# A graph-attention layer on one core: GpSimd makes the last head's score at tiles 0, 1 and 3 of a group instead of 1, 2 and 3

## The chip, the core and the metric

The kernel runs on one core of a Trainium2 chip. The metric is the device time of one execution in microseconds (us), the median of several runs. Engines: TensorE (PE; its weight loads are PEld), VectorE (DVE), ScalarE (ACT), GpSimd (POOL) and SyncE (SP, here only a DMA queue).

## The reference, cut to what matters

N = 8192 nodes, 256 features, H = 4 heads of D = 64. `adj` is a random 0/1 matrix of 8192 x 8192.

```python
support = (inputs @ weight).reshape(-1, H, D).transpose(1, 0, 2)
f1 = einsum('hnd,hd->hn', support, weight_u)[:, None, :]
f2 = einsum('hnd,hd->hn', support, weight_v)[:, :, None]
masked = leaky_relu(f1 + f2, 0.2) * adj_mat
mask = masked != 0
e = where(mask, exp(masked - rowmax), 0)
attn = e / e.sum(axis=2)
out = einsum('hnm,hmd->hnd', attn, support)          # then heads side by side
out = out + bias + inputs @ proj_w.T + proj_b
result = layernorm(inputs + out)
```

## The kernel before, in words

exp(leaky_relu(f1 + f2)) is factored, so that the score of one tile and one head is only `max(r, q) * adjacency`: `r` holds a value for each query node, broadcast to all partitions, `q` one for each key node.

**Tiling.** The query nodes are cut into CH = 8 chunks of 1024 (index c), the key nodes into MT = 64 tiles of 128 (index s). S = c*64 + s numbers the tiles. Four tiles (I = 4) make a group, since one fp32 word of the transposed adjacency holds the fp8 values of four tiles; a chunk has 16 groups, the program 128. Ahead of the chunks lies a stage that makes support (`W`), its projections and the residual part, and writes the latter to DRAM.

**A group's start, "the turn".** At the tile with S % 4 == 2, after that tile's numerators and the mask sums of the tile before, PE turns the adjacency of the next group (`turn_adj`, 8 transposes, L764). It first waits until VectorE has made all its scores of the present group (`e_ready`), because VectorE reads the adjacency words straight from the PSUM banks that the turn writes. Then ACT copies the words to SBUF (`adjT`, L373, two copies), VectorE starts its 13 scores of the next group once both copies are done, and POOL issues the two adjacency loads (L286) for a later group into the buffers that the turn has freed.

**Scores.** A score is one tile and one head, 128 x 1024 fp32, and goes into a slot of `e`. VectorE makes it with one instruction (L717, `r` from SBUF, words from PSUM) and has ED = 7 slots in turn. POOL can't read PSUM and needs two: the maximum (`last_max`, L322) and the product with `adjT` (`last_score`, L332); it has EP = 4 slots in turn. `POOL_TILES = (1, 2, 3)` names the tiles of a group whose last head (head 3) is POOL's; VectorE makes the rest, four scores at tile 0 and three at each other. The tables `made`, `place` and `made_last` are built from it, and every wait on a score is computed from them.

**Slots come free** when PE has used the score (`e_used`) and its second reader is through. The last head of an even tile has a mask, made by ACT (`mask_ready`). That of an odd tile has none; its sums are made by `denominators` (L855), once per group after the numerators of tile 3 (`e_used_last`). POOL's wait in `last_max` follows this:

```python
before = made_last[i - EP]
pool.wait_ge(e_used, before * H + LAST + 1)
if before % 2:
    pool.wait_ge(e_used_last, before // I + 1)
else:
    pool.wait_ge(mask_ready, mask_count(before, LAST))
```

**POOL's order** in a group: the product of its first tile (after `adjT_ready`), maximum and product of the second and the third, the maximum of the next group's first tile, the two loads. `add_Y`, a DMA that adds the residual rows to `z` (L304), comes at s = 32 and 36 of each chunk but the first.

**PE's order** per tile: numerators (32 matmuls, L839, eight for each head in the order of the heads), at tile 3 the denominators (8, L855), the mask sums of the tile before (L872, L877), at tile 2 the turn, at some tiles a turn back of the results of the chunk before (L895). At s = 1 of the first chunk it also waits for `parts_ready`, the end of VectorE's `weights()` (L580 to L605), which follows VectorE's seventh score.

**ACT's order** per tile: in chunk 0 the scaling of one tile of W (L411), at tile 3 the copies to `adjT`, the masks (L424: 4 at even tiles, 3 at odd ones), then work of the chunk before. A tile's masks wait for the mask sums of two tiles back.

**VectorE** also finishes the chunk before between its scores: 16 small denominator steps from s = 5, 8 row statistics from s = 39 (L679), L683 at s = 47 and 48, L687 at s = 51, and `shift` (L691, output `nmr`, 128 x 8, two inputs in SBUF) at s = 52, right behind the first score of that group.

Of the kernel before, what the change touches and what calls it, by code (L numbers as in the profile page):

```python
# [8 lines left out]
def build(nc, x, adj, weight, weight_u, weight_v, bias, proj_w, proj_b, out):  # L9
# [27 lines left out]
    I = UM // P  # L37
    GC = MT // I
    LAST = H - 1
    POOL_TILES = (1, 2, 3)  # L40
    ED = 7
    EP = 4
    EB = ED + EP
# [15 lines left out]
    with ctx:  # L59
# [157 lines left out]
        DEN_STEPS = 16  # L217
        NP = len(POOL_TILES)
        made = [(S, h) for S in range(CH * MT) for h in range(H) if h < LAST or S % I not in POOL_TILES]
        place = {k: i for i, k in enumerate(made)}  # L220
        made_last = [S for S in range(CH * MT) if S % I in POOL_TILES]
        place_last = {S: i for i, S in enumerate(made_last)}
# [57 lines left out]
        def _(pool):  # L280
# [25 lines left out]
            def last_max(i):  # L306
# [3 lines left out]
                if i == 0:  # L310
                    pool.wait_ge(r0_ready, H)
                    pool.wait_ge(q_ready, H)
                if c and s < I and S % I == POOL_TILES[0]:
                    pool.wait_ge(r_loaded[c % 2], ((c + 1) // 2) * 16)
# [10 lines left out]
            def last_score(i):  # L325

                S = made_last[i]
                G = S // I
                if S % I == POOL_TILES[0]:
                    pool.wait_ge(adjT_ready, 2 * G + 2)  # L330
# [10 lines left out]
            for c in range(CH):  # L341
                for s in range(MT):
                    S = c * MT + s
                    if S % I in POOL_TILES:
                        i = place_last[S]
# [607 lines left out]
```

## Time and profile before

| | |
|---|---|
| median of 3 runs | 2568.58 us (2568.53 to 2571.73) |
| profiled execution | 2571.06 us |
| its span, first to last instruction | 2569.3 us |
| busy share PE, POOL, ACT, DVE | 96%, 87%, 86%, 83% |
| chain that ended last | PE 72%, DVE 10%, ACT 10%, issue 7%, DMA 1% |
| granted TensorE clock, mean | 0.993 |
| DVE L717, scores | 1664 instructions, 1273 ns each |
| POOL L322 and L332 | 384 each, 2861 and 2417 ns |

The profiled execution lies 2.48 us above the median, 1.76 us of it outside the span. Times in rows are microseconds from the start of the span. The main stage starts at 160 us. A turn is seen as a row of L764 with 8 matmuls, so the distance of two such rows is the period of a group.

### The profile page before, as it was taken

What the parts mean: (1) busy time and instruction counts of PE and PEld (TensorE: products, weight loads), DVE (VectorE), ACT (ScalarE), POOL (GpSimd) and SP (SyncE); (2) the same over time, 40 slices, a digit from 0 to 9 for tenths busy, and PEclk for the clock granted to TensorE, in tenths of its full rate; (3) what the DMA queues carried; (4) which work ended last, traced back from release to release, by engine and by line L of the source; (5) the groups of instructions that cost most, each with busy time, mean ns of one, the idle gap of its engine ahead of it and who ended that gap; (6) DMA issues with size and microseconds to landing.
All of it is one profiled execution on the core that took longest, in us unless ns stands there. A gap on an engine that the chain in (4) does not pass through costs nothing.

```text
span 2569.3 us, 57267 instructions
## 1 busy us (share of the span) xinstructions
PE 2468.9 (96%) x23910; PEld 1098.9 (43%) x23910; DVE 2123.3 (83%) x2092; ACT 2220.5 (86%) x2790; POOL 2235.9 (87%) x1064
## 2 busy tenths in 40 slices
PE   7978999999999999999999999999999999999996
PEld 6842222344444444444434444444444444344432
DVE  3367777888888889898988888888898889898886
ACT  1259999999899998989889998989889998999885
POOL 1048888899999999999999999999999999999994
PEclk9989999999999999999999999999999999999998
DMA  5333333534344444443535353534444434343531
GB/s 136 134 76 26 26 26 29 63 26 41 36 51 59 34 42 34 75 34 26 51 42 67 26 50 27 79 30 34 43 42 67 34 34 42 42 34 26 50 34 42
DMA packets 149730, 120.20 MB, mean 47 GB/s; under 512 B 5344, under 2 KB 137696, under 8 KB 149472
## 3 DMA queue, kind: packets, MB, share of 16 engines
q0 software_dynamic: 139776, 83.90, 36.5%
q1 hardware_dynamic: 9696, 32.64, 3.9%
q8 instruction: 188, 3.08, 0.5%
q14 instruction: 70, 0.57, 0.1%
HBM read 300.94 MB, written 16.91 MB: 124 GB/s over the span
## 4 chain that ended last, share of the span: by engine, by line
PE 72%; DVE 10%; ACT 10%; issue 7%; DMA 1%; SPq 0%; DVEq 0%; POOL 0%; ACTq 0%; POOLq 0%
PE psum L839 50%; DVE e L717 9%; ACT mask L424 8%; PE psum L872 5%; PE psum L764 4%; PE psum L855 4%; PE psum L877 2%; PE psum L794 2%; PE psum L800 2%; ACT W L411 1%; PE psum L771 1%; PE psum L895 1%; DMA sumT<-in_L_gnn_proj_b 0%; ACT adjT L373 0%; DMA z<-y_rows 0%
## 5 line engine op out<-in xcount | busy, mean ns | idle before, releaser
L717 DVE SCALAR_TENSOR_TENSOR e<-r,q,psum 128x1024 f32<-128x1024 f32 x1664 | 2009.3, 1273 | 330.5 <-ACT adjT L373 327.5
L424 ACT ACTIVATE mask<-e,negq 128x1024 uint8<-128x1024 f32 x1792 | 1908.6, 1143 | 173.2 <-PE psum L877 173.2
L839 PE MATMUL psum<-e,W 128*32 128x512 f32 x16384 | 1951.0, 594 | 39.3 <-ACT W L411 26.7
L322 POOL TENSOR_SCALAR e<-r,q 128x1024 f32<-128x1024 f32 x384 | 1098.5, 2861 | 105.8 <-PE psum L855 95.4
L839 PEld LDWEIGHTS psum<-e,W 128*32 128x32 f32 x16384 | 681.2, 110 | 938.6 <-issue 508.8
L332 POOL TENSOR_TENSOR e<-e,adjT 128x1024 f32<-128x1024 f32 x384 | 928.2, 2417 | 27.6 <-ACT adjT L373 3.8
L872 PE MATMUL psum<-mask,wM 128*8 128x512 bf16 (+1 forms) x3584 | 395.3, 379 | 0.0
L872 PEld LDWEIGHTS psum<-mask,wM 128*8 128x8 bf16 (+1 forms) x3584 | 140.7, 88 | 268.5 <-issue 154.6
L286 POOL DMA_DIRECT2D adj<-in_adj x256 | 199.9, 781 | 39.3 <-PE psum L764 33.2
L877 PE MATMUL psum<-adjT,wA 128*30 128x512 fp8e4 x1024 | 204.0, 395 | 0.0
L373 ACT COPY adjT<-psum 128x512 f32<-128x512 f32 x256 | 136.8, 586 | 32.9 <-PE psum L764 30.7
L764 PE MATMUL psum<-ident,adj 128*128 128x128 f32 x1024 | 139.9, 280 | 19.4 <-DVE e L717 18.6
L764 PEld LDWEIGHTS psum<-ident,adj 128*128 128x128 f32 x1024 | 109.7, 140 | 77.4 <-DVE e L717 49.0
L855 PE MATMUL psum<-e,cE 128*2 128x512 f32 x1024 | 133.6, 592 | 0.0
L300 POOL DMA_DIRECT2D y_rows<-e x16 | 8.8, 548 | 122.7 <-DVE e L555 122.7
L380 ACT COPY W<-psum 128x256 f32<-128x256 f32 x64 | 23.8, 373 | 101.6 <-PE psum L794 101.6
L555 DVE TENSOR_TENSOR e<-psum,sumT 128x256 f32<-128x256 f32 x64 | 27.2, 425 | 76.6 <-PE psum L800 76.6
L877 PEld LDWEIGHTS psum<-adjT,wA 128*30 128x30 bf16 x1024 | 52.3, 96 | 44.7 <-issue 3.3
L794 PE MATMUL psum<-z,e 128*128 128x264 f32 x256 | 68.5, 391 | 1.4 <-issue 1.4
L411 ACT ACTIVATE W<-W,C 128x64 f32<-128x64 f32 x256 | 67.2, 334 | 0.0
L800 PE MATMUL psum<-z,e 128*128 128x256 f32 x256 | 66.6, 383 | 0.0
L855 PEld LDWEIGHTS psum<-e,cE 128*2 128x2 f32 x1024 | 26.9, 85 | 79.8 <-issue 79.8
(92 smaller groups left out, 471.1 us busy)
## 6 DMA issues: line engine op xcount, KB each, us to landing
adj<-in_adj POOLq DMA_DIRECT2D x256, 256.0 KB, 7.1
r<-r_rows SPq DMA_DIRECT2D x7, 2048.0 KB, 10.4
e<-in_x SPq DMA_DIRECT2D x16, 512.0 KB, 3.6
y_rows<-e POOLq DMA_DIRECT2D x16, 512.0 KB, 2.9
z<-y_rows POOLq DMA_DIRECT2D x16, 512.0 KB, 10.0
out<-z SPq DMA_DIRECT2D x16, 512.0 KB, 2.6
z<-in_L_gnn_weight SPq DMA_DIRECT2D x1, 256.0 KB, 2.8
sumT<-in_L_gnn_proj_w SPq DMA_DIRECT2D x1, 256.0 KB, 8.5
```

What stands on the lines that cost most here:

```text
L286: pool.dma_start(adj_8[:, u % AB, :, :], adj_v[c, g, a]).then_inc(adj_loaded[u % AB], 16)
L322: nc.gpsimd.tensor_scalar(e[:, e_slot(S, LAST), :], r[:, c % 2, LAST, :], q[:, s, LAST:H], None, ALU.max).then_inc(max_ready, 1)
L332: nc.gpsimd.tensor_tensor(e[:, e_slot(S, LAST), :], e[:, e_slot(S, LAST), :], adjT[:, G % TG, :, S % I], ALU.mult).then_inc(e_ready_last, 1)
L373: nc.scalar.copy(adjT[:, G % TG, a * HB:(a + 1) * HB, :].rearrange("p n b -> p (n b)").bitcast(fp32), psum[:, XB + a, :]).then_inc(adjT_re ...
L424: nc.scalar.activation(mask[:, S % 2 * H + h, :, 1], e[:, e_slot(S, h), :], ACT.Sign, bias=negq[:, s, h:h + 1]).then_inc(mask_ready, 1)
L717: nc.vector.scalar_tensor_tensor(e[:, e_slot(S, h), :], r[:, c % 2, h, :], q[:, s, h:h + 1], words[:, :, s % I], ALU.max, ALU.mult).then_i ...
L764: last = nc.tensor.transpose(psum[:, XB + a, j * P:(j + 1) * P], adj_8[:, u % AB, j, :].bitcast(fp32), ident[:, :])
L794: ins = nc.tensor.matmul(psum[:, j % 2, 0:F + 2 * H], xT[:, g % 2, k, j * P:(j + 1) * P], Bs[:, k, :], start=(k == 0), stop=(k == KT - 1))
L839: ins = nc.tensor.matmul(psum[t * DT:(t + 1) * DT, h, :], W[:, s, h, k * DT:(k + 1) * DT], e[:, e_slot(S, h), a * HB:(a + 1) * HB], start= ...
L855: ins = nc.tensor.matmul(psum[t * DT:t * DT + ER, DBANK, :], cE[:, s // 2, :], e[:, e_slot(c * MT + s, LAST), a * HB:(a + 1) * HB], start= ...
L872: nc.tensor.matmul(psum[t * DT:t * DT + rows, DBANK, :], wM[:, s, h, :] if h < 2 else wM2[:, s, h - 2, :], mask_bf[:, S % 2 * H + h, a * H ...
L877: ins = nc.tensor.matmul(psum[t * DT:t * DT + M2 + AR, DBANK, :], wA[:, s, :], adjT[:, G % TG, a * HB:(a + 1) * HB, s % I], start=False, s ...
```

## The change

```diff
-    POOL_TILES = (1, 2, 3)
+    POOL_TILES = (0, 1, 3)
```

That is the whole diff. POOL still makes three last-head scores of a group (two at odd tiles, one at an even one), VectorE 13, now three at tile 0 and four at tile 2. What moves is shown in three places.

POOL, the order of one group in the steady part of the program (`max_ready` is POOL's own semaphore), before:

```order
L332 TENSOR_TENSOR e<-e,adjT 128x1024 [waits max_ready,adjT_ready]
L322 TENSOR_SCALAR e<-r,q 128x1024 [waits e_used_last,e_used]
L332 TENSOR_TENSOR e<-e,adjT 128x1024 [waits max_ready]
L322 TENSOR_SCALAR e<-r,q 128x1024 [waits mask_ready,e_used]
L332 TENSOR_TENSOR e<-e,adjT 128x1024 [waits max_ready]
L322 TENSOR_SCALAR e<-r,q 128x1024 [waits e_used_last,e_used]
L286 DMA adj_8<-in_adj 128x4x512 [waits adj_turned] x2
```

and with the change:

```order
L332 TENSOR_TENSOR e<-e,adjT 128x1024 [waits max_ready,adjT_ready]
L322 TENSOR_SCALAR e<-r,q 128x1024 [waits mask_ready,e_used]
L332 TENSOR_TENSOR e<-e,adjT 128x1024 [waits max_ready]
L322 TENSOR_SCALAR e<-r,q 128x1024 [waits e_used_last,e_used]
L332 TENSOR_TENSOR e<-e,adjT 128x1024 [waits max_ready]
L322 TENSOR_SCALAR e<-r,q 128x1024 [waits e_used_last,e_used]
L286 DMA adj_8<-in_adj 128x4x512 [waits adj_turned] x2
```

The kinds and their order stay. The products now serve tiles 0, 1 and 3 instead of 1, 2 and 3. The first maximum waited for the denominators of the group that PE is just finishing (slot of its tile 1); now it waits for a mask of that group's tile 0. The slot of tile 1 is taken one maximum later.

POOL at s = 32 of a chunk, the place of `add_Y`, before:

```order
L286 DMA adj_8<-in_adj 128x4x512 [waits adj_turned] x2
L304 DMA z<-y_rows 128x1024 [waits turn_taken]
L332 TENSOR_TENSOR e<-e,adjT 128x1024 [waits max_ready,adjT_ready]
L322 TENSOR_SCALAR e<-r,q 128x1024 [waits e_used_last,e_used]
L332 TENSOR_TENSOR e<-e,adjT 128x1024 [waits max_ready]
```

and with the change:

```order
L286 DMA adj_8<-in_adj 128x4x512 [waits adj_turned] x2
L332 TENSOR_TENSOR e<-e,adjT 128x1024 [waits max_ready,adjT_ready]
L304 DMA z<-y_rows 128x1024 [waits turn_taken]
L322 TENSOR_SCALAR e<-r,q 128x1024 [waits mask_ready,e_used]
L332 TENSOR_TENSOR e<-e,adjT 128x1024 [waits max_ready]
```

The DMA is issued one product later, since tile 0 is now one of POOL's.

VectorE around `shift` at s = 52 (the same rows before and with the change):

```order
L717 SCALAR_TENSOR_TENSOR e<-r,q,psum 128x1024 [waits mask_ready,e_used,adjT_ready]
L691 SCALAR_TENSOR_TENSOR nmr<-mv,rstd 128x8 [waits rstd_ready]
L717 SCALAR_TENSOR_TENSOR e<-r,q,psum 128x1024 [waits mask_ready,e_used] x12
```

The 13 scores of the group keep their count; behind `shift` come now head 1 and 2 of tile 0 and then tile 1, where head 3 of tile 0 stood between them.

## Rows read from the trace of the kernel before

**Rows 1.** The page's busy times (us, share of the span, instructions).

```profile
PE 2468.9 (96%) x23910; PEld 1098.9 (43%) x23910; DVE 2123.3 (83%) x2092; ACT 2220.5 (86%) x2790; POOL 2235.9 (87%) x1064
```

**Rows 2.** The waits: engine, line, releaser: us in total, times, longest.

```profile
POOL e L322 <- PE psum L855: 95.4, 106, 1.6
```

**Rows 3.** Timeline, PE, a group at PE's pace, with `add_Y` (start, us, instruction).

```profile
1529.46 1.09 PE L764 MATMUL psum<-ident,adj 128*128 128x128 f32 x8
...
1539.13 3.80 PE L839 MATMUL psum<-e,W 128*32 128x512 f32 x32
...
1547.39 1.09 PE L764 MATMUL psum<-ident,adj 128*128 128x128 f32 x8
```

**Rows 4.** Timeline, PE, around s = 52; in brackets idle time and releaser.

```profile
1602.75 1.10 PE L764 MATMUL psum<-ident,adj 128*128 128x128 f32 x8
...
1608.54 4.41 PE L839 MATMUL psum<-e,W 128*32 128x512 f32 x32
...
1622.61 1.09 PE L764 MATMUL psum<-ident,adj 128*128 128x128 f32 x8 [0.71 <-DVE e L717]
```

**Rows 5.** Timeline, DVE, the same stretch.

```profile
1604.55 1.28 DVE L717 SCALAR_TENSOR_TENSOR e<-r,q,psum 128x1024 f32<-128x1024 f32 x1 [2.03 <-ACT adjT L373]
1605.75 2.50 DVE L691 SCALAR_TENSOR_TENSOR nmr<-mv,rstd 128x8 f32<-128x8 f32 x1
1608.17 14.38 DVE L717 SCALAR_TENSOR_TENSOR e<-r,q,psum 128x1024 f32<-128x1024 f32 x12
```

**Rows 6.** Timeline, POOL, from the group before to the turn after.

```profile
1590.83 2.84 POOL L322 TENSOR_SCALAR e<-r,q 128x1024 f32<-128x1024 f32 x1 [1.07 <-PE psum L855]
...
1604.25 1.56 POOL L286 DMA_DIRECT2D adj<-in_adj  x2
1605.83 2.39 POOL L332 TENSOR_TENSOR e<-e,adjT 128x1024 f32<-128x1024 f32 x1
1608.48 2.84 POOL L322 TENSOR_SCALAR e<-r,q 128x1024 f32<-128x1024 f32 x1 [0.27 <-PE psum L855]
...
1623.57 1.56 POOL L286 DMA_DIRECT2D adj<-in_adj  x2 [1.64 <-PE psum L764]
```

**Rows 7.** L691 alone, its seven instructions between scores: ns min/median/max.

```profile
L691 DVE SCALAR_TENSOR_TENSOR nmr<-mv,rstd x7: 1667/2197/2501, 726.1 to 2486.3; 128x8 f32<-128x8 f32 x7
```

**Rows 8.** Timeline, turn and POOL's first product at the last s = 52.

```profile
2483.31 1.10 PE L764 MATMUL psum<-ident,adj 128*128 128x128 f32 x8
...
2486.09 2.38 POOL L332 TENSOR_TENSOR e<-e,adjT 128x1024 f32<-128x1024 f32 x1
```

**Rows 9.** Timeline, ACT, the copies behind the turn at 1622.61.

```profile
1623.30 1.07 ACT L373 COPY adjT<-psum 128x512 f32<-128x512 f32 x2 [0.50 <-PE psum L764]
```

**Rows 10.** Timeline, POOL, an `add_Y` of the same chunk.

```profile
1514.27 0.96 POOL L304 DMA_DIRECT2D z<-y_rows  x1
```

**Rows 11.** Timeline of the start, POOL, and one DVE piece of `weights()`.

```profile
164.13 3.32 POOL L322 TENSOR_SCALAR e<-r,q 128x1024 f32<-128x1024 f32 x1 [10.34 <-issue]
...
167.60 2.65 POOL L332 TENSOR_TENSOR e<-e,adjT 128x1024 f32<-128x1024 f32 x1
...
168.24 2.29 DVE L599 TENSOR_TENSOR r<-r,wM 128x256 f32<-128x256 f32 x1
170.24 3.35 POOL L322 TENSOR_SCALAR e<-r,q 128x1024 f32<-128x1024 f32 x1
```

**Rows 12.** Timeline of the start, PE, tiles 0 and 1 of chunk 0.

```profile
159.76 5.34 PE L839 MATMUL psum<-e,W 128*32 128x512 f32 x32 [2.30 <-DVE e L717]
...
173.94 5.11 PE L839 MATMUL psum<-e,W 128*32 128x512 f32 x32 [8.61 <-issue]
```

**Rows 13.** Timeline of the start, ACT, one mask and one scaling of W.

```profile
162.53 1.14 ACT L424 ACTIVATE mask<-e,negq 128x1024 uint8<-128x1024 f32 x1
163.58 1.06 ACT L411 ACTIVATE W<-W,C 128x64 f32<-128x64 f32 x4
```

**Rows 14.** Windows, 60 us of chunk 0: us, PE, PEld, DVE, ACT, POOL, PEclk, DMA share, GB/s.

```profile
240.00:300.00 60.00, 54.75 (x544) 17.47 (x540) 46.56 (x40) 58.61 (x96) 51.53 (x25) 1.00 0.35 28
```

## The prediction, made before the changed kernel ran

> **What bounds the kernel now.** I read the busy times first [rows 1]: PE works through 96% of the span, the other three through 83 to 87%. So PE's own work is the floor, and only what makes PE wait can move the time. The waits come next [rows 2]: POOL waited 95.4 us for the denominators, at the maximum L322; nowhere in that view does PE wait for POOL. Then the distance of two turns in PE's timeline. At PE's own pace it is 1547.39 - 1529.46 = 17.93 us [rows 3]. In chunk 0, where ACT also scales W, ACT is the busiest, 58.61 of 60 us, and PE has 54.75 [rows 14]. Around s = 52 it is 1622.61 - 1602.75 = 19.86 us, and PE stands before the second turn until VectorE is done [rows 4]. There VectorE sets the period: it starts 1.80 us after the turn and ends its 13th score at 1622.55 [rows 5], 0.06 before the next turn. Below, T is the start of the group's turn.
>
> **Why one small instruction matters.** In that stretch `shift` (L691), 128 x 8 elements, took 2.50 us. It began at 1605.75 and ended at 1608.25, POOL's product ran from 1605.83 to 1608.22 [rows 5, 6]. All seven took 1.67 to 2.50 us [rows 7]. I read it as `shift` being held back until POOL's product is over, and each microsecond of that is one of the period. The Trainium skill has a rule for this (SBUF — State Buffer, "Who interferes with whom"): a VectorE instruction with two inputs in SBUF and a GpSimd instruction that reads SBUF exclude each other, and the later one is blocked for the whole of the other. By that rule, the trace agrees: 2.50 us. A score L717 has one input in SBUF and one in PSUM, and ran through.
>
> **The change, part by part.**
>
> *Work.* The counts are the same: 384 maxima and 384 products on POOL, 1664 scores on VectorE, the same masks, matmuls and DMAs. Cost 0 on each engine.
>
> *POOL's wait goes.* The 95.4 us came from the slot of tile 1, wanted while PE had not yet done that group's denominators. With the change the first maximum wants the slot of tile 0, which PE used four tiles earlier, and tile 1's slot one maximum later, about 5 us on, against a longest wait of 1.6 [rows 2]. The wait goes to about 0. Since POOL keeps nobody waiting, that in itself gives 0. What is late next on POOL is the turn, at the loads L286.
>
> *But the product starts earlier.* At s = 52 POOL's loads began 1604.25 - 1602.75 = 1.50 us after T, because of the 1.07 us that POOL had waited at 1590.83 [rows 4, 6]. Without this POOL is free at 1603.18, and the turn is what it waits for. Where it did wait for the turn, the loads began at T + 0.96 (1623.57 - 1622.61) [rows 4, 6], and with 1.58 us from load to product (1605.83 - 1604.25) the product begins at T + 2.54. Before, it began at T + 3.08 here, and at T + 2.78 in the last chunk (2486.09 - 2483.31) [rows 8]; the five others lie at 2.75 to 2.86, and all seven sum to 19.79. `shift` arrives at T + 3.00 (1605.75 - 1602.75), behind the start of the product either way, and is let go at its end. Gain: 19.79 - 7 x 2.54 = **2.0 us**. All of it counts as long as VectorE sets the turn: the group would still take 19.86 - 0.54 = 19.32 us, against 17.93 for PE, and ACT was ready 0.50 us before it was given the turn [rows 9], about the largest shift.
>
> *VectorE delivers in another order.* PE's wait at tile 0, where 32 matmuls took 4.41 us [rows 4] against 3.80 at pace [rows 3], goes, since head 3 of tile 0 no longer stands in VectorE's queue behind `shift`; tile 1 gets its heads one score earlier. But the turn waits for the 13th score, whose time is the same. What PE saves at tiles 0 and 1 it waits longer at the turn: 0. The fourth score of tile 2 is VectorE's tenth, done about T + 1.80 + 10 x 1.20 = T + 13.8 (14.38 / 12 = 1.20 each [rows 5]), and PE wants it after three heads of tile 2, which starts no earlier than T + 9.67 + 3.80 = T + 13.5 [rows 3], so at T + 16.3.
>
> *POOL's new due times.* Tile 0 first: its product ends at T + 2.54 + 2.39 = T + 4.93. PE wants head 3 of tile 0 a quarter of a tile's 3.80 us and the mask sums ahead of tile 1, at about T + 8.4. Tile 1: maximum and product later, 4.93 + 2.84 + 0.08 + 2.39 = T + 10.24. PE wants it after three heads of eight matmuls, T + 9.67 + 24/32 x 3.80 = T + 12.5 [rows 3]; 2.3 us are left. With `add_Y`, 0.96 us [rows 10], and POOL 0.5 late from the other `add_Y` group, and 0.7 for slower pieces beside that transfer (an estimate: what the pieces at 164.13 and 167.60 have over 2.84 and 2.39 [rows 6, 11]), it is T + 12.4: just in time. In chunk 0 PE has slack [rows 14]. Cost 0; should the 14 `add_Y` groups each miss by 0.3, 4 us.
>
> *The start.* POOL's first maximum can't begin before 164.13 for a reason that the trace does not show, and its first product ends at 170.25 [rows 11]. Before, that was tile 1's; now PE needs it for head 3 of tile 0, which was done by 165.1 [rows 12]. A head of that tile took 5.34 / 4 = 1.3 us, with the clear behind it (a third of a head or more) and a slower restart I allow 2.7: PE is done at 173.0. It could not go on before 173.94 in any case (`parts_ready`, 8.61 us of idle [rows 12]), so the later score hides behind `weights()`. ACT makes one mask and scales one tile of W behind it, 1.14 + 1.06 us [rows 13], done at 172.5. The margin is 0.9 us. If the cover were gone (`weights()` earlier, or POOL later), each microsecond would count. Tile 1 itself ran 5.11 us against 3.80 at pace, as PE had stood still; now it will have worked shortly before. That may give back up to 1.3 us, or cost as much if the margin fails. I take the middle of the better half, **0.4 us**.
>
> *Sum.* 2.0 + 0.4 = 2.4 us less: 2571.06 - 2.4 = 2568.7 against the profiled execution's own time. That execution lies 2.48 above the median of the runs, 2568.58, so the forecast for the median is **2566.2 us**, 0.09% less. A measurement of this kernel can tell about 0.2%, 5 us, from no change: the verdict should be "same".
>
> **The rivals.**
>
> *A. `shift` loses twice (slower).* Before, a gap of 0.27 us or more lay between POOL's product and its next maximum, made by the very wait that goes [rows 6]. With the change the maximum follows at once. If it takes its turn ahead of `shift`, `shift` waits 2.84 us more in each of seven groups: 7 x 2.84 = 19.9, less the 2.4: 2586 us. It decides from the point where POOL's next piece is issued before the product ends. By the rule of the skill named above, whoever starts first holds the port for its whole instruction; with the maximum first, that gives these 2586 us. Against it: at the start L599 was held to 170.53, behind a product ending at 170.25, with a maximum issued at 170.24, and it was the maximum that grew, to 3.35 from 2.84 [rows 6, 11]. VectorE went first. Chance 0.10.
>
> *B. POOL becomes PE's releaser (slower).* Products for tiles 0 and 1 come too late. With 2.3 us of margin at tile 1 this needs slower POOL pieces than any row shows outside `add_Y`; a miss of 0.3 us in those 14 groups gives 2570, 0.3 in all 112 groups of chunks 1 to 7 gives 2566 + 34 = 2600. Chance 0.04 for the second.
>
> *C. `shift` gets clear of the product (faster).* If POOL's product no longer stood in its way, at most the whole of `shift` would go, 7 x 2.20 = 15.4 us: 2553. It would need POOL to start after T + 3.00, and everything moves it earlier. Chance 0.05.
>
> *D. Nothing moves at all.* The loads were anchored to the turn already, or the start neither gives nor takes: 2568.6. It lies within my range and counts as "same".
>
> **How the numbers follow.** Forecast and D 0.81, A 0.10, B 0.04, C 0.05. The runs before spread by 3.2 us, so the upper end goes to 2572.5 (no gain, the start 1.3 worse, `add_Y` groups some us), the lower end to 2562.5 (the start's 1.3 in full, and ACT's slack used up in every chunk, plus 1 us of spread). A to C are left outside, 0.19. Faster by over 0.2%: C and a little of the forecast's tail, 0.08. Slower: A, B and a little tail, 0.15. Same: 0.77.
>
> **What would show it.** In the profile after: the wait of L322 for L855 near zero; the loads at T + 0.96 in nearly every group from chunk 1 on; L691 at about 2.0 us, ending with POOL's product; the period over s = 52 at 19.3 us, PE's wait before that turn grown from 0.71 to some 1.3 us, and no stall at tile 0; all other groups with the periods of before; no wait of PE for POOL but one at the start, from 163 to 170 us. L691 at 5 us would make A right, a PE wait for L332 in the steady part B, L691 at 0.2 us C.

## The result, and the profile after

| | before | after |
|---|---|---|
| median of 20 runs | 2568.78 us | 2574.79 us |
| lowest to highest | 2567.64 to 2571.73 | 2570.34 to 2577.28 |
| span of the profiled execution | 2569.3 us | 2572.1 us |
| first turn of the main stage to last turn | 2337.30 us | 2343.23 us |

The ratio is 1.0021 with a 95% interval of 1.0014 to 1.0028: 6.0 us slower by the medians, where I had forecast 2.4 us faster and given "slower by over 0.2%" a chance of 0.15. The measured time lies above my range.

The last line of the table is the sharpest measure. Where the first turn of the main stage lies differs between the thirteen profiles of this study by up to 3.7 us (180.15 to 183.80), while the groups away from `shift` have the same periods before and after, to hundredths. In the profile before it is 2520.79 - 183.49, after it is 2524.10 - 180.87 (timeline of PE, first and last row of the turn behind the start):

```profile
180.87 1.09 PE L764 MATMUL psum<-ident,adj 128*128 128x128 f32 x8
...
2524.10 1.09 PE L764 MATMUL psum<-ident,adj 128*128 128x128 f32 x8
```

The difference is 5.93 us. I compared the 126 periods between these turns one by one. All but seven agree within 0.03 us. The seven are the groups over s = 52 of chunks 1 to 7, and they are longer by 1.07, 0.87, 0.86, 0.55, 0.84, 0.85 and 0.85 us: 5.9 us in sum. So the whole loss lies where I had put the gain.

The same stretch after, one engine at a time (start, us, instruction; in brackets idle time and releaser). PE, against [rows 4]:

```profile
1602.94 1.10 PE L764 MATMUL psum<-ident,adj 128*128 128x128 f32 x8
...
1610.24 3.12 PE L839 MATMUL psum<-e,W 128*32 128x512 f32 x24 [0.26 <-DVE e L717]
...
1623.35 1.09 PE L764 MATMUL psum<-ident,adj 128*128 128x128 f32 x8 [1.61 <-DVE e L717]
```

VectorE, against [rows 5]:

```profile
1604.74 1.28 DVE L717 SCALAR_TENSOR_TENSOR e<-r,q,psum 128x1024 f32<-128x1024 f32 x1 [2.02 <-ACT adjT L373]
1605.94 3.05 DVE L691 SCALAR_TENSOR_TENSOR nmr<-mv,rstd 128x8 f32<-128x8 f32 x1
1608.92 14.38 DVE L717 SCALAR_TENSOR_TENSOR e<-r,q,psum 128x1024 f32<-128x1024 f32 x12
```

POOL, against [rows 6]:

```profile
1603.90 1.56 POOL L286 DMA_DIRECT2D adj<-in_adj  x2 [0.51 <-PE psum L764]
1605.48 2.39 POOL L332 TENSOR_TENSOR e<-e,adjT 128x1024 f32<-128x1024 f32 x1
1607.87 2.83 POOL L322 TENSOR_SCALAR e<-r,q 128x1024 f32<-128x1024 f32 x1
```

How to read it: POOL's wait in front of the maximum is gone, the loads begin 0.96 us after the turn and the product ends at T + 4.93 (1605.48 + 2.39 - 1602.94), both as forecast here and in five more of the seven groups. In chunk 1 the loads begin at T + 1.28 and the product at T + 2.86, just as before the change. But the maximum now begins in the very moment in which the product ends, and `shift` does not end there: it ends at 1608.99, 1.12 us later. The period is 1623.35 - 1602.94 = 20.41 us. The seven instances of `shift`, against [rows 7] (ns: min, median, max):

```profile
L691 DVE SCALAR_TENSOR_TENSOR nmr<-mv,rstd x7: 2752/3053/3060, 723.4 to 2488.8; 128x8 f32<-128x8 f32 x7
```

The waits after, against [rows 2]: L322 no longer waits for L855 at all, and the loads wait longer for the turn (127.2 us in all, 33.2 before). PE's matmuls wait for POOL once, at the start.

```profile
POOL adj L286 <- PE psum L764: 127.2, 104, 3.2
...
PE psum L839 <- POOL e L332: 10.1, 1, 10.1
```

### The profile page after: what moved, and what is told of

It is laid out like the page before. It is cut to its first block, busy times and chain, and to the rows that moved or that the text cites. A ratio compares the mean times of both kernels' runs of the same rounds, so it can differ in the third digit from the quotient of the medians.

```text
span 2572.1 us, 57267 instructions
## 1 busy us (share of the span) xinstructions
PE 2463.4 (96%) x23910; PEld 1096.7 (43%) x23910; DVE 2129.1 (83%) x2092; ACT 2221.6 (86%) x2790; POOL 2237.8 (87%) x1064
## 3 DMA queue, kind: packets, MB, share of 16 engines
q8 instruction: 188, 3.08, 0.5%
## 4 chain that ended last, share of the span: by engine, by line
PE 77%; ACT 10%; DVE 8%; issue 4%; DMA 1%; POOL 0%; SPq 0%; DVEq 0%; ACTq 0%; POOLq 0%
PE psum L839 55%; ACT mask L424 8%; DVE e L717 7%; PE psum L872 6%; PE psum L764 4%; PE psum L855 4%; PE psum L877 3%; PE psum L794 2%; PE psum L800 2%; ACT W L411 1%; PE psum L895 1%; PE psum L771 1%; DMA sumT<-in_L_gnn_proj_b 0%; DMA z<-y_rows 0%; ACT adjT L373 0%
## 5 line engine op out<-in xcount | busy, mean ns | idle before, releaser
L717 DVE SCALAR_TENSOR_TENSOR e<-r,q,psum 128x1024 f32<-128x1024 f32 x1664 | 2009.4, 1273 | 329.6 <-ACT adjT L373 327.9
L322 POOL TENSOR_SCALAR e<-r,q 128x1024 f32<-128x1024 f32 x384 | 1097.7, 2859 | 10.6 <-issue 10.6
L286 POOL DMA_DIRECT2D adj<-in_adj x256 | 200.1, 782 | 132.2 <-PE psum L764 127.2
L373 ACT COPY adjT<-psum 128x512 f32<-128x512 f32 x256 | 136.8, 586 | 35.4 <-PE psum L764 33.2
L855 PE MATMUL psum<-e,cE 128*2 128x512 f32 x1024 | 133.6, 592 | 0.0
L855 PEld LDWEIGHTS psum<-e,cE 128*2 128x2 f32 x1024 | 26.9, 85 | 79.8 <-issue 79.8
```

The costliest lines, as they stand in the source:

```text
L286: pool.dma_start(adj_8[:, u % AB, :, :], adj_v[c, g, a]).then_inc(adj_loaded[u % AB], 16)
L322: nc.gpsimd.tensor_scalar(e[:, e_slot(S, LAST), :], r[:, c % 2, LAST, :], q[:, s, LAST:H], None, ALU.max).then_inc(max_ready, 1)
L373: nc.scalar.copy(adjT[:, G % TG, a * HB:(a + 1) * HB, :].rearrange("p n b -> p (n b)").bitcast(fp32), psum[:, XB + a, :]).then_inc(adjT_re ...
L717: nc.vector.scalar_tensor_tensor(e[:, e_slot(S, h), :], r[:, c % 2, h, :], q[:, s, h:h + 1], words[:, :, s % I], ALU.max, ALU.mult).then_i ...
L855: ins = nc.tensor.matmul(psum[t * DT:t * DT + ER, DBANK, :], cE[:, s // 2, :], e[:, e_slot(c * MT + s, LAST), a * HB:(a + 1) * HB], start= ...
```

## The experiments

My theory after the result (G, for gap): the tiles are innocent. The slot wait had left POOL idle for some tenths of a microsecond behind its first product, and in that gap `shift` got through. With the wait gone, the next maximum starts first, and `shift` stays held for the first 1.1 us of the maximum's run. The rival T: POOL's scores for tiles 0 and 1 come too late for PE, or VectorE's new order costs the time. Eleven kernels ran; each is compared with the kernel before on the same chip, whose median there was 2569.2 to 2570.3 us.

### The wait put back, tiles as changed

```diff
-    EP = 4
+    EP = 3
```

(on the changed kernel; POOL has three slots, so the slot of tile 1 is wanted before the denominators again)

> The changed kernel with 3 POOL slots instead of 4. Tiles 0, 1, 3 stay POOL's, but the slot of tile 1 is again wanted before that group's denominators, so POOL's wait between its first product and the next maximum comes back. Theory G (the closed gap lets POOL's maximum read SBUF ahead of the waiting shift, L691): L691 falls from 3.05 to about 2.0 to 2.3 us, the group over s = 52 from 20.4 to 19.3 to 19.6, total about 2568 to 2569, that is 6 us under the changed kernel. Rival T (the tiles themselves, by their due times on PE, cost the time): the wait for L855 comes back and the total stays at 2574 to 2576.

Measured: 2567.63 us against 2569.27, ratio 0.9996 (0.9987 to 1.0005). `shift`'s median is 2.18 us, the period 1620.97 - 1601.42 = 19.55. DVE and POOL around it:

```profile
1604.43 2.18 DVE L691 SCALAR_TENSOR_TENSOR nmr<-mv,rstd 128x8 f32<-128x8 f32 x1
...
1604.18 2.39 POOL L332 TENSOR_TENSOR e<-e,adjT 128x1024 f32<-128x1024 f32 x1
1607.16 2.83 POOL L322 TENSOR_SCALAR e<-r,q 128x1024 f32<-128x1024 f32 x1 [0.58 <-PE psum L855]
```

The product ends at 1606.57, `shift` at 1606.61, the maximum begins at 1607.16. The wait for the denominators is back, 95.8 us in all. With tiles 0, 1 and 3 and the wait, the kernel is as fast as before. T falls.

### The wait taken away, tiles as before

```diff
-    ED = 7
-    EP = 4
+    ED = 6
+    EP = 5
```

(on the kernel before: POOL has five slots, VectorE gives up one)

> The kernel before (tiles 1, 2, 3) with 5 slots for POOL and 6 for VectorE instead of 4 and 7. POOL's wait for the denominators should go although no tile moves. Theory G: L691 rises from 2.2 to 3.05 us, the group over s = 52 to 20.4, total 2574 to 2576, the whole loss of the change without the change. Rival T (it is the tiles): total stays at 2569. A miss of its own would be VectorE waiting for its sixth slot, seen as L717 waiting for PE or ACT masks; by the times in the trace the slots are free about 1 us ahead.

Measured: 2573.96 us against 2569.24, ratio 1.0019 (1.0010 to 1.0028). No wait for the denominators is left, `shift` and the maximum stand as in the changed kernel:

```profile
1605.71 3.05 DVE L691 SCALAR_TENSOR_TENSOR nmr<-mv,rstd 128x8 f32<-128x8 f32 x1
...
1605.25 2.40 POOL L332 TENSOR_TENSOR e<-e,adjT 128x1024 f32<-128x1024 f32 x1
1607.63 2.84 POOL L322 TENSOR_SCALAR e<-r,q 128x1024 f32<-128x1024 f32 x1
```

Period 20.41, from the first turn to the last 2343.09 us. Only the seven groups over s = 52 differ from the kernel before by more than 0.04 us, so VectorE's lost slot costs nothing. The loss is had without moving a tile, to 0.15 us. With the experiment above this settles which part of the change costs: the wait that it removes.

### `shift` with one input in PSUM, in both kernels

```diff
+                if c < CH - 1:
+                    nc.vector.reciprocal(scratch[:, 352:360], std[:, :])
                 nc.vector.reciprocal(rstd[:, :], std[:, :]).then_inc(rstd_ready, 1)
...
-                nc.vector.scalar_tensor_tensor(nmr[:, :], mv[:, :, 0], -1.0, rstd[:, :], ALU.mult, ALU.mult).then_inc(nmr_ready, 1)
+                nc.vector.scalar_tensor_tensor(nmr[:, :], mv[:, :, 0], -1.0, scratch[:, 352:360], ALU.mult, ALU.mult).then_inc(nmr_ready, 1)
```

> The changed kernel, with a second copy of rstd in a free piece of PSUM as shift's second input, so that L691 has one input in SBUF. It adds one reciprocal of 0.2 us per chunk. Theory P (two SBUF inputs against POOL's reads): L691 takes 0.2 us in all seven places, the group over s = 52 falls from 20.4 to PE's 17.9 or so, at most 18.2, total 2574.8 - 7 x 2.3 = 2558 to 2560. Rival (the small instruction is slow for another reason, such as the semaphore or the strided input): L691 stays near 3 us and the total at 2575.

> The kernel before with shift's second input in PSUM. Theory P: L691 0.2 us, total 2568.8 - 7 x 1.65 = 2557 to 2558, and with it the whole difference between the two tile tables is gone (e2 and e4 agree within 1.5 us). Rival T: e4 lies 6 us below e2.

Measured: 2557.42 us for the changed tiles (0.9958, 0.9946 to 0.9971) and 2557.16 for those before (0.9959, 0.9946 to 0.9971). In the first, `shift` runs through in the middle of POOL's product, which reads SBUF from 1599.89 to 1602.29:

```profile
1600.35 0.15 DVE L693 SCALAR_TENSOR_TENSOR nmr<-mv,psum 128x8 f32<-128x8 f32 x1
...
1599.89 2.40 POOL L332 TENSOR_TENSOR e<-e,adjT 128x1024 f32<-128x1024 f32 x1
1602.27 2.83 POOL L322 TENSOR_SCALAR e<-r,q 128x1024 f32<-128x1024 f32 x1
```

The period is PE's own, 1615.29 - 1597.35 = 17.94. One operand moved to PSUM is worth 11 to 12 us to the kernel before and makes both tile tables equal, to 0.3 us. The second SBUF input is what POOL's reads exclude, as the Trainium skill has it (SBUF — State Buffer, "Who interferes with whom"). The hold for the whole of the other instruction, which the prediction took from the same section of the Trainium skill, fits the product here, to within 0.05 us of its end. It does not fit the maximum, as the next experiment shows.

### `shift` at other places

```diff
-                    if h == 0 and s == 52:
+                    if h == 2 and s == 52:
                         shift(c - 1)
```

and `h == 0 and s == 53` in two others, one on each kernel.

> The changed kernel with shift behind the third score of s = 52 instead of the first, so that it arrives at T + 5.45, about 0.5 us after POOL's maximum has begun. If the maximum blocks for a first part of 1.1 us, L691 takes 0.7 to 0.8 us, the group over s = 52 18.1 us, total 2558 to 2560. If a maximum blocks whoever arrives during its whole run, L691 takes 2.4 us and the total is 2570 or so. If it only blocks what was waiting before it began, L691 takes 0.16 us and the group 17.93.

> The changed kernel with shift one tile later, behind the first score of s = 53. It then arrives about 1.7 us after the start of POOL's second maximum. If a maximum blocks only for its first 1.1 to 1.4 us (the reading part), L691 takes 0.2 us and the total is 2558 to 2560. If it blocks for the whole of its 2.84 us, L691 takes about 1.2 us, the group over s = 52 about 18.6, total about 2562 to 2564. If shift was slow for a reason of its own place (the semaphore, the first score behind it), it stays near 3 us and 2575.

> The kernel before with shift behind the first score of s = 53. There POOL's maximum began 0.5 to 0.7 us later than in the changed kernel, at about T + 5.7, so that shift at T + 6.58 comes 0.85 us after its start, within the 1.1 us. L691 takes 0.3 to 0.5 us, the group over s = 52 17.9 to 18.0, total 2557 to 2558, the same as for the changed kernel with shift there (2557.0).

Measured: 2557.85 us (0.9953, 0.9941 to 0.9966), 2557.00 (0.9957, 0.9944 to 0.9971) and 2559.24 (0.9959, 0.9945 to 0.9972). First `h == 2`, then `s == 53` on the changed kernel:

```profile
1601.30 0.68 DVE L691 SCALAR_TENSOR_TENSOR nmr<-mv,rstd 128x8 f32<-128x8 f32 x1
...
1600.86 2.84 POOL L322 TENSOR_SCALAR e<-r,q 128x1024 f32<-128x1024 f32 x1
```

```profile
1601.19 0.16 DVE L691 SCALAR_TENSOR_TENSOR nmr<-mv,rstd 128x8 f32<-128x8 f32 x1
...
1599.55 2.84 POOL L322 TENSOR_SCALAR e<-r,q 128x1024 f32<-128x1024 f32 x1
```

In the first, `shift` arrives 0.44 us after the maximum's start and ends at 1601.98, 1.12 after it. In the second it arrives 1.64 after the start, with 1.2 us of the maximum still to run, and is not held. So a maximum of 2.84 us holds `shift` for its first 1.1 us, a product to its end. On the kernel before my expectation missed the place: head 3 of tile 0 still stands ahead of s = 53 there, `shift` came 2.03 us into the maximum and took 0.16 us, not 0.3 to 0.5.

### A gap made by hand

```diff
                         last_score(i)
+                        if s == 52:
+                            nc.gpsimd.memset(spare[:, c * 16:(c + 1) * 16], 0.0)
```

on the changed kernel, and once more with `spare` of 128 x 256 written whole.

> The changed kernel with one small POOL memset (128 x 16, writes only) between the product and the next maximum, at s = 52 of each chunk alone; no wait on anything is added. Theory G (what counts is whether POOL's next reading instruction is issued right behind the product): L691 falls from 3.05 to 1.9 to 2.1 us, ending within 0.1 us of the product, the group over s = 52 to 19.3 us, total about 2567, as I had forecast for the change. Rival W (the slot waits matter in another way than by their gap): L691 stays at 3.05 and the total at 2575.

> As the kernel with the small memset, but the memset is 128 x 256, so that the reading maximum starts some 0.3 us or more behind the product instead of 0.04. If a gap of the size seen in the kernel before (0.26 us and more) is enough whatever makes it, L691 falls to 2.0 us and the group over s = 52 to 19.3, total about 2567 to 2568. If a write-only instruction blocks shift as well, L691 stays at 3 us or grows, total 2575 or more.

Measured: 2574.62 us (1.0020, 1.0011 to 1.0029) and 2576.60 (1.0028, 1.0019 to 1.0038). Both missed. The small one, then the large one:

```profile
1607.12 3.10 DVE L694 SCALAR_TENSOR_TENSOR nmr<-mv,rstd 128x8 f32<-128x8 f32 x1
...
1606.66 2.39 POOL L333 TENSOR_TENSOR e<-e,adjT 128x1024 f32<-128x1024 f32 x1
1609.00 0.11 POOL L351 MEMSET spare<- 128x16 f32 x1
1609.09 2.85 POOL L323 TENSOR_SCALAR e<-r,q 128x1024 f32<-128x1024 f32 x1
```

```profile
1605.10 3.31 DVE L694 SCALAR_TENSOR_TENSOR nmr<-mv,rstd 128x8 f32<-128x8 f32 x1
...
1604.64 2.39 POOL L333 TENSOR_TENSOR e<-e,adjT 128x1024 f32<-128x1024 f32 x1
1606.98 0.30 POOL L351 MEMSET spare<- 128x256 f32 x1
1607.28 2.85 POOL L323 TENSOR_SCALAR e<-r,q 128x1024 f32<-128x1024 f32 x1
```

The small memset left only 0.04 us between product and maximum, which says little. The large one left 0.25, and `shift` still ended 1.13 us after the maximum's start, in six of seven chunks; in chunk 1 alone it got through, 0.04 us after the product's end. An idle gap of 0.26 us or more did let `shift` through, in all seven places of the kernel before and of the one with three slots. Whether a write-only instruction in the gap is what spoils it, or the memset's gap is a hair too short, these runs do not settle: the shortest idle gap, 0.26 us, is hardly longer than 0.25, and the others are 0.46 us and more.

### What is waiting: a wide and a narrow dummy

```diff
                     if h == 0 and s == 52:
+                        nc.vector.scalar_tensor_tensor(spare[:, :], negq[:, 0:48, :].rearrange("p t h -> p (t h)"), -1.0,
+                                                       q[:, 0:48, :].rearrange("p t h -> p (t h)"), ALU.mult, ALU.mult)
+                    if h == 0 and s == 53:
                         shift(c - 1)
```

on the changed kernel; the narrow one has 8 elements.

> The changed kernel with an added dummy of 128 x 192 elements in shift's place (two inputs in SBUF, output used by nobody) and shift itself at s = 53. If the size of the waiting instruction decides who goes first at the product's end (the wide ones of the start did), the dummy takes 2.3 to 2.4 us, and the maximum behind it grows by some 0.3 us. If the place decides, it loses to the maximum and takes 3.3 to 3.4 us.

> As the kernel with the wide dummy, but the dummy has 8 elements of contiguous inputs. If size decides, it takes 3.05 us like shift. If shift's own operands (the strided mean) or its semaphore were the reason, it takes 2.0 us, ending with the product.

Measured in one execution each: 2582.60 and 2582.99 us. The dummies, wide and narrow, each with the maximum ahead of which it did not get:

```profile
1609.37 3.25 DVE L738 SCALAR_TENSOR_TENSOR spare<-negq,q 128x192 f32<-128x192 f32 x1
...
1611.29 2.84 POOL L323 TENSOR_SCALAR e<-r,q 128x1024 f32<-128x1024 f32 x1
```

```profile
1609.34 3.04 DVE L738 SCALAR_TENSOR_TENSOR spare<-negq,q 128x8 f32<-128x8 f32 x1
...
1611.25 2.83 POOL L323 TENSOR_SCALAR e<-r,q 128x1024 f32<-128x1024 f32 x1
```

Neither size nor `shift`'s own operands or semaphore decide: three different instructions with two SBUF inputs were held there in all seven places. The totals are higher still for two reasons. The dummy pushes `shift`, now at s = 53, into POOL's second product, where it waits again: 0.61 us for each of the seven groups, 4.3 in all. And two groups right behind, in chunks 3 and 4, take 1.6 to 1.7 us more. There PE had waited 1.90 us for VectorE, and the 32 matmuls behind the turn took 5.14 and 5.34 us where the changed kernel has 3.64. The granted clock had fallen. PE around the turn with the wide dummy, and a window behind it:

```profile
1330.86 1.23 PE L768 MATMUL psum<-ident,adj 128*128 128x128 f32 x8 [1.90 <-DVE e L718]
1332.01 5.14 PE L843 MATMUL psum<-e,W 128*32 128x512 f32 x32
...
1332.00:1337.00 5.00, 5.00 (x37) 1.26 (x40) 4.26 (x4) 3.84 (x5) 4.98 (x4) 0.69 0.86 65
```

The third figure from the end is the clock, 0.69 of full as the mean of the window; at the same place the changed kernel, after a wait of 1.62 us, has 1.00. Behind the turn of chunk 2 PE had waited the same 1.90 us, and the clock stayed at 1.00. So a stall of VectorE can cost PE more than its own length, and did in two places of seven.

## Why the prediction was wrong, point by point

**The bound.** Right: PE's pace and, in seven groups, VectorE with `shift` in its chain. No other period moved.

**"Work: 0".** Right; the counts are the same and the scores took 1273 ns as before.

**"POOL's wait goes".** Right, 95.4 us to none, and the loads' wait for the turn rose to 127.2.

**"`shift` is let go at the product's end", a gain of 2.0 us.** This is the step that failed. The product did end earlier, at T + 4.93. But `shift` ended at T + 6.05, since the maximum behind the product went first and held it 1.12 us more. Seven times 1.12 is 7.8. Before, `shift` had ended 0.2 us behind the products in sum, and the products now end 1.7 us earlier in sum: 7.8 - 0.2 - 1.7 = 5.9, against the 5.93 measured between the turns. The 2.0 us was itself too large by 0.3, since I took T + 2.54 for all seven products and chunk 1 stayed at T + 2.86. A reading was loose as well: in the group shown, the product's row begins at T + 3.08 and `shift`'s at T + 3.00, so `shift` did not arrive "behind the start of the product either way". It was held all the same. `shift`'s row overlaps by 0.08 us the score ahead of it (1604.55 + 1.28 = 1605.83 [rows 5]), so row starts this close do not tell who came first.

I had seen that the removed wait was the gap (rival A), and set it aside on one row of the start, where L599 had gone ahead of a maximum [rows 11]. I took a single meeting in another context for a rule of who goes first. The rival's price was wrong too: 2.84 us each, the whole maximum, 2586 us in all; `shift` is held for 1.1 us of it. The cast L596 in the trace before could have warned me that a maximum does not hold for its whole length. Its three instances read

```profile
L596 DVE CAST wM<-r x3: 520/1180/1261, 164.8 to 171.0; 128x256 bf16<-128x256 f32 x3
```

and the first, of 1261 ns, began 0.63 us after the start of POOL's first maximum and ended at 166.02, 1.44 us before the maximum did (164.13 + 3.32 [rows 11]). It is an instruction of another kind beside a longer maximum, so it does not give the 1.12 us, which stands in no row of before. With that figure the rival would have stood at 2568.6 - 2.0 + 7.8 = 2574.4 us, close to the 2574.8 that were measured.

**"VectorE delivers in another order: 0".** Right in the sum, since the turn waits for the 13th score. I had said that no stall would be left at tile 0; one of 0.26 us is, as `shift` ended later than I thought, and the wait at the turn became 1.61 us, not 1.3.

**"POOL's new due times: 0".** Right. The only waits of PE for POOL in the main stage are fractions of a microsecond in its weight loads, and the kernel with the changed tiles and the wait put back is no slower than before.

**"The start: 0.4 us less, hidden behind `weights()`".** The cover held, but with nothing to spare where I had a margin of 0.9 us. PE waited 10.1 us for POOL's first product where before it had waited 8.61 for `weights()`. Its eight matmuls ended at 170.76 and the clear behind them at 170.97, `weights()` at 170.72. The 0.4 us did not appear: tile 1, which was to get shorter, took 5.46 us against 5.11 before, and from the end of `weights()` to the first turn PE took 10.15 us against 9.66. Over the thirteen profiles tile 1 takes 4.6 to 6.0 us, and the distance from L561 to the first turn 33.7 to 35.9 us, with either tile table, so no run shows a gain or a loss of this size.

**Rivals B and C** did not happen. C's way out, a `shift` clear of POOL's reads, is real, though: with it moved or fed from PSUM, five of the kernels above beat both (2557.0 to 2559.2), by 10.0 to 12.5 us against the kernel before. Between the turns it is 10.4 to 11.2 us. That is less than C's 15.4, since these groups then run into PE's own period of 17.94 us.

**What stays open.** Why at the start instructions of `weights()` go ahead of a maximum issued right behind a product, and why with the large memset one of seven did. The meeting at the start was no accident: in nine of the thirteen profiles L599 or L603, with two SBUF inputs, waits there for the end of POOL's product, and in all nine it goes first and ends some 0.3 us behind the product; the maximum is then longer, 3.17 to 3.37 us. The product of those nine meetings is longer too than elsewhere (2.56 to 2.65 against 2.40), which may hide an idle moment as in the kernel before. That was not tried.

## What to carry to other kernels

A wait removed on an engine with slack is not free if its idle moment was what let a neighbour's instruction through: ask who used the gap, not only who owned the wait. When a trace shows one collision, look up every instruction that met the same partner in other rows, for how long it was held and who went first, before a rule is made of one meeting. And a tiny instruction between long ones can cost more than all it computes: give it one PSUM operand, or a place where its neighbour does not hold it (here 1.64 us into a maximum), before tuning the long ones.

## What the runs showed of the hardware that I had not expected

A POOL TENSOR_SCALAR of 128 x 1024 (2.84 us) keeps an 8-element VectorE instruction with two SBUF inputs from ending before 1.12 to 1.15 us after its start, and lets one through that arrives 1.64 us after it; a TENSOR_TENSOR (2.39 us) keeps it to within 0.05 us of its end. A VectorE instruction that has waited 1.6 to 1.9 us for a product still loses to a TENSOR_SCALAR issued at the product's end, in 7 of 7 places in the changed kernel, and so do two others in its place (8 or 192 elements). At the program's start it is the other way round, in 9 of 9 meetings. A memset of 0.3 us between them did not help in 6 of 7, an idle 0.26 us or more did each time. After PE had idled 1.90 us ahead of a turn, the granted clock fell in two of seven places, to 0.69 as the mean of the next 5 us in one.
